# The first head group's preparation, spread over three engines

## The diff under test

For the first group alone the work is shared. ScalarE squares the q, k and v columns of each pair of tiles as soon as VectorE has copied them, into a part of `probs`, which is free there. VectorE sums the squares in two instructions instead of three: one for the first eight tiles, after the sixth copy, and one for the last eight, after the eighth. VectorE scales k and q; GpSimd scales v. Of the split, VectorE makes all casts of q and the first cast of k's first part; ScalarE makes k's other five. VectorE makes the subtractions as before. TensorE's first transpose also waits for GpSimd's scaling of v. The other groups stay as they are.

```diff
@@ -964,8 +964,9 @@
         s_rden = sem("rden"); s_rnu = sem("rnu"); s_heads = sem("heads"); s_head = sem("head")
         s_bqk = sem("big_qk"); s_bmax = sem("big_max"); s_bm = sem("big_m"); s_bneg = sem("big_neg"); s_btr = sem("big_tr"); s_bqT = sem("big_qT")
         s_stats = sem("stats"); s_mv = sem("mv"); s_var = sem("var"); s_root = sem("root"); s_x3 = sem("x3"); s_x3T = sem("x3T"); s_x3f = sem("x3f")
-        s_routing = sem("routing"); s_logits = sem("logits"); s_lgf = sem("logits_taken"); s_route = sem("route"); s_shift = sem("shift"); s_e = sem("exp_routing"); s_parts = sem("weights"); s_cT = sem("cT"); s_cTf = sem("cTf")
-
+        s_routing = sem("routing"); s_logits = sem("logits"); s_lgf = sem("logits_taken"); s_route = sem("route"); s_shift = sem("shift"); s_e = sem("exp_routing"); s_parts = sem("weights"); s_sq0 = sem("first_squares"); s_v0 = sem("first_v"); s_cT = sem("cT"); s_cTf = sem("cTf")
+
+        first_squares = probs[:].rearrange("p r h t -> p (r h t)")[:, 0:3 * TILES * GW].rearrange("p (w i c) -> p w i c", w=3, i=TILES)
         rows_of = lambda w: qkv[:, w].rearrange("p i (h d) -> p (i h) d", d=HD)
         inv_of = lambda w: inv[:, w * TILES * GH:(w + 1) * TILES * GH]
         per_head = lambda a: a.rearrange("p (x o) -> p x o", o=1).broadcast_to([P, TILES * GH, HD])
@@ -1008,6 +1009,9 @@
                 for n in range(2):
                     pool.affine_select(out=later_f[:, n, :], in_=later_f[:, n, :], compare_op=ALU.is_ge, fill=HIDE, base=0,
                                        pattern=[[1 - 2 * n, P]], channel_multiplier=2 * n - 1).then_inc(s_pads, 1)
+                pool.wait_ge(s_pads, 5)
+                pool.wait_ge(s_inv, 1)
+                pool.tensor_tensor(v_pad[:, 0].rearrange("p i h c -> p (i h) c")[:, :, 0:HD], rows_of(2), per_head(inv_of(2)), ALU.mult).then_inc(s_v0, 1)
                 pool.wait_ge(s_half, 4)
                 for c in range(CHUNKS):
                     tiles = slice(c * CT, (c + 1) * CT)
@@ -1028,7 +1032,16 @@
                 for b in range(0, 8, 2):
                     act.wait_ge(s_x2T, b + 1)
                     act.activation(xT[:, b // 4, (b % 4) * CHUNK:(b % 4 + 1) * CHUNK], banks[:, b, :], ACT.Copy).then_inc(s_x2f_act, 1)
+                for b in range(PROJ):
+                    act.wait_ge(s_qkv, b + 1)
+                    act.activation(first_squares[:, :, 2 * b:2 * b + 2, :], qkv[:, :, 2 * b:2 * b + 2, :], ACT.Square)\
+                       .then_inc(s_sq0 if b + 1 < PROJ else s_sq, 1 if b + 1 < PROJ else 3)
                 lengths(0)
+                for part in range(3):
+                    act.wait_ge(s_left, part) if part else act.wait_ge(s_unit, 3)
+                    for at, x in enumerate(K_PARTS):
+                        if x == part and (part or at != K_PARTS.index(0)):
+                            act.activation(k_slots[:, :, at * HD:(at + 1) * HD], rows_of(1), ACT.Copy).then_inc(s_slots, 1)
                 with act.Fori(0, GROUPS // 2) as gg:
                     for a in range(2):
                         g = gg * 2 + a
@@ -1172,10 +1185,40 @@
                 dve.wait_ge(s_pads, 5)
                 dve.tensor_copy(later[:], later_f[:]).then_inc(s_const, 1)
 
+                def first_lengths(half_of):
+                    if half_of:
+                        dve.wait_ge(s_sq, 3)
+                    else:
+                        dve.wait_ge(s_sq0, PROJ // 2)
+                    tiles = slice(half_of * TILES // 2, (half_of + 1) * TILES // 2)
+                    dve.tensor_reduce(ss[:].rearrange("p (w i h) -> p w (i h)", w=3, i=TILES)[:, :, half_of * TILES // 2 * GH:(half_of + 1) * TILES // 2 * GH],
+                                      first_squares[:, :, tiles, :].rearrange("p w i (h d) -> p w (i h) d", d=HD), AX_X, ALU.add)\
+                       .then_inc(s_ss if half_of else s_red, 1 if half_of else 2)
+
+                def first_units():
+                    dve.wait_ge(s_tau, 1)
+                    dve.tensor_tensor(rows_of(0), rows_of(0), per_head(inv_of(0)), ALU.mult).then_inc(s_unit, 2)
+
+                def first_slots(part):
+                    dve.wait_ge(s_left, part) if part else dve.wait_ge(s_unit, 3)
+                    for at, x in enumerate(Q_PARTS):
+                        if x == part:
+                            dve.tensor_copy(q_slots[:, :, at * HD:(at + 1) * HD], rows_of(0)).then_inc(s_slots, 1)
+                    if part == 0:
+                        at = K_PARTS.index(0)
+                        dve.tensor_copy(k_slots[:, :, at * HD:(at + 1) * HD], rows_of(1)).then_inc(s_slots, 1)
+
                 for b in range(PROJ):
                     take_projection(0, b, b)
-                for n in range(11):
-                    stage(0, 0, n)
+                    if b == PROJ // 2 + 1:
+                        first_lengths(0)
+                first_lengths(1)
+                stage(0, 0, 4)
+                first_units()
+                for part in range(3):
+                    first_slots(part)
+                    if part < 2:
+                        stage(0, 0, 7 + 2 * part)
                 for n in range(TURNS):
                     take_turn(0, 0, n, n % 8)
 
@@ -1315,6 +1358,8 @@
 
                     if n == 0:
                         pe.wait_ge(s_slots, (g + 1) * SLOT_WRITES)
+                        if type(g) is int:
+                            pe.wait_ge(s_v0, 1)
                     if n >= ring:
                         pe.wait_ge(s_trev, g * TURNS + n - ring + 1)
                     buf = (q_slots, k_slots)[n // 2 % 2]
```

## What the kernel has to compute

```python
T, C, H = 2048, 256, 16; D = C // H          # 16 heads of 16
q, k, v = (_l2norm((x @ w.T).reshape(B, T, H, D).transpose(0, 2, 1, 3)) for w in (wq, wk, wv))
scores = jnp.einsum('bhqd,bhkd->bhqk', q, k) * tau[0]
p = softmax(where(causal, scores, -inf), axis=-1)
out = jnp.einsum('bhqk,bhkd->bhqd', p, v)    # heads joined, * nu[0]
x = _layernorm(x + out)

def _l2norm(v): return v / (jnp.linalg.norm(v, axis=-1, keepdims=True) + 1e-8)
```

## Baseline

| | |
|---|---|
| time, median of 3 runs | 1706.15 us (1701.97 to 1707.42) |
| the profiled execution | 1702.97 us, span 1701.2 us |
| busy, share of the span | TensorE 80%, VectorE 61%, ScalarE 48%, GpSimd 35% |
| attention's start, 757 to 775 us: busy | TensorE 12.61, VectorE 7.53, ScalarE 0, GpSimd 0 us |
| 775 to 804 us: busy | TensorE 3.85, VectorE 26.57, ScalarE 1.65, GpSimd 0 us |
| 804 to 820 us: busy | TensorE 9.50, VectorE 7.40, ScalarE 3.08, GpSimd 0 us |
| a product of 128x1024 on GpSimd (128 of them, state space) | 2.36 us, mean |

### One profiled run, no edit

One profiled execution on the slowest core, in us unless ns is written; L12 is line 12 of the kernel. 1 busy time (PEld: TensorE's weight loads), 2 busy tenths in 40 slices (PEclk: granted clock), 3 DMA queues, 4 the chain that ended last, 5 costly groups with the idle time before them and its releaser, 6 DMA issues. The chain is left out here.

```text
span 1701.2 us, 21720 instructions
## 1 busy us (share of the span) xinstructions
PE 1365.9 (80%) x7405; PEld 779.6 (46%) x7405; DVE 1036.8 (61%) x1509; ACT 808.3 (48%) x1117; POOL 587.8 (35%) x462
## 2 busy tenths in 40 slices
PE   4267687888877888873899998989719999999997
PEld 2022132243224324462434344333218888888886
DVE  2378996988798897138362733622555545555446
ACT  3567557756673552210485764867512222222221
POOL 3277786668676555020000000000022323333233
PEclk8676578998897899886999998999859999999998
DMA  4143432433243331000000000000033122321121
GB/s 166 51 141 107 158 130 82 141 119 106 91 151 110 109 129 61 0 20 0 2 1 2 2 2 3 1 2 2 5 100 114 63 87 91 90 84 62 59 63 56
DMA packets 67341, 117.56 MB, mean 69 GB/s; under 512 B 7584, under 2 KB 17056, under 8 KB 67232
## 3 DMA queue, kind: packets, MB, share of 16 engines
q1 hardware_dynamic: 67232, 116.19, 20.6%
HBM read 109.61 MB, written 6.55 MB: 68 GB/s over the span
## 5 line engine op out<-in xcount | busy, mean ns | idle before, releaser
L1048 ACT ACTIVATE probs<-banks 128x1024 f32<-128x1024 f32 (+3 forms) x320 | 269.0, 894 | 151.3 <-PE banks L1362 99.2
L225 POOL TENSOR_TENSOR h<-h,c_rep 128x1024 f32<-128x1024 f32 x128 | 302.3, 2362 | 65.1 <-DVE h L541 57.4
L541 DVE TENSOR_TENSOR_SCAN h<-decay,h_last,banks 128x512 f32<-128x512 f32 x256 | 324.6, 1268 | 0.0
L305 ACT ACTIVATE decay<-decay,a_rep 128x512 f32<-128x512 f32 x256 | 177.5, 717 | 122.0 <-DMA decay<-step_sizes 121.3
L531 DVE TENSOR_TENSOR banks<-banks,b_rep 128x512 f32<-128x512 f32 x256 | 173.6, 679 | 93.3 <-PE banks L701 93.3
L1570 POOL TENSOR_TENSOR h_lo<-e_hid,h_hi 128x512 fp32r<-128x512 f32 x96 | 124.1, 1292 | 283.7 <-ACT h_hi L1594 283.7
L1586 ACT ACTIVATE silu<-banks 128x512 f32<-128x512 f32 x96 | 57.4, 598 | 311.7 <-PE banks L1703 311.7
L1359 PE MATMUL banks<-qT,kT 128*128 128x512 bf16 (+3 forms) x640 | 167.9, 361 | 33.6 <-issue 20.1
L1622 DVE TENSOR_TENSOR gu<-silu,banks 128x512 f32<-128x512 f32 x96 | 66.1, 688 | 188.5 <-PE banks L1703 187.5
L1015 POOL TENSOR_TENSOR a_rstd<-a_var,half 128x4 f32<-128x4 f32 x4 | 4.1, 1017 | 470.3 <-DVE a_var L1204 470.3
L701 PE MATMUL banks<-du_hi,pick 32*128 32x512 f32 x256 | 73.9, 579 | 109.7 <-DVE h L541 87.9
(11 more groups left out here) (229 smaller groups left out, 2368.1 us busy)
## 6 DMA issues: line engine op xcount, KB each, us to landing
decay<-step_sizes SPq DMA_DIRECT2D x256, 256.0 KB
c_ring<-routing_weights SPq DMA_DIRECT2D x64, 192.0 KB, 2.8
c_ring<-routing_weights SPq DMA_DIRECT2D x64, 128.0 KB, 2.9
gu_raw<-in_gu_wT_dram SPq DMA_DIRECT2D x8, 768.0 KB, 4.5
step_sizes<-v SPq DMA_DIRECT2D x4, 1024.0 KB, 4.9
c_ring<-routing_weights SPq DMA_DIRECT2D x64, 64.0 KB, 2.4
down_raw<-in_down_wT_dram SPq DMA_DIRECT2D x8, 384.0 KB, 5.2
x_tok<-in_x_dram SPq DMA_DIRECT2D x4, 512.0 KB, 7.8
```

The costliest lines, as they stand in the source:

```text
L225: pool.tensor_tensor(h[:, Q % HELD, j:j + 2, :], h[:, Q % HELD, j:j + 2, :], c_rep[:, c % 2:c % 2 + 1, :].broadcast_to([P, 2, CHUNK]), ALU ...
L305: act.activation(decay[:, K % DECAYS, :], decay[:, K % DECAYS, :], ACT.Exp, scale=a_rep[:, column(K)]).then_inc(s_exp, 1)
L541: dve.tensor_tensor_scan(h[:, Q % HELD, j, :], decay[:, K % DECAYS, :], banks[:, U + K % 4, :], h_last[:, column(K)], ALU.mult, ALU.add).t ...
L1048: act.activation(probs[:, u % RING, 2 * hp:2 * hp + 2, off:], banks[:, 2 * (w % 2):2 * (w % 2) + 2, off:], ACT.Exp).then_inc(s_exp, 1)
```

## Timing with the edit

About level: a run takes 0.26% less time than it did.

The changed kernel takes 1699.76 us (median of 20 runs, 1695.77 to 1706.61); the kernel before, in as many runs, 1703.18 us. The ratio is 0.9974, 95% interval 0.9965 to 0.9982: 4.4 us faster, with 3.1 to 6.0 us inside the interval. (It is not the ratio of the two medians, which lie 3.4 us apart; the two means lie 4.5 us apart.) That the time of 1699.1 us was met within 0.7 us is luck: it was reckoned as 7.0 us off 1706.15, the median of three runs of before, and with more runs that median lies 3 us lower, so a base that was too slow made up for a gain that was too large. The gain of 0.26% also falls on the less likely side of the forecast: within 0.3% had been given a chance of 0.28, faster by over 0.3% one of 0.66. The interval, 0.18 to 0.35%, reaches into both.

The account below looks back on a forecast made before the run. VectorE's back-to-back preparation was taken as the bound, TensorE waiting 28.91 us. Gains of 4.1, 1.22, 1.25, 0.5 and 0.25 us made 7.3, less 0.3 for signals: about 7.0 us, giving 1699.1 us, range 1694.5 to 1703.5.

Parts of the forecast that it names:

- the squares leave VectorE's chain: First group's preparation: squares on ScalarE beside the projection and half the sums early, to gain about 4.1 of 7.5 us.
- The delay of the last projection: Early half of the sums delays the seventh copy, and the last projection waiting for it, by about 1.05 us.
- v on GpSimd: Scaling v, 1.22 us, leaves VectorE for GpSimd, which has about 10 us before anything waits for it.
- The casts on ScalarE: In the split's three parts, casts shared with ScalarE at 0.99 us a pass, to gain 1.25, 0.5 and 0.25 us.
- signals between engines: Hand-overs between engines in the preparation, to take some 0.3 us off the summed gain of 7.3 us.
- The way to a slower kernel: ScalarE writes slots' 16-element pieces at say 4 us a cast: 12.5 us lost, about 1713 us; slower had chance 0.06.
- what leaves VectorE's chain comes off the end: Time saved before the first transposes shortens the whole, provided ScalarE and GpSimd keep pace and the attention loop starts earlier.

## Review

### Why the gain came, and why it was smaller than predicted

The prediction named 7.0 us and its direction was right; 4.4 us were measured (interval 3.1 to 6.0), and 5.69 us up to the first transpose. One term of its sum had the wrong sign: taking the scaling of v off VectorE was to gain 1.22 us and cost 0.60.

- **The main cause, as predicted: the squares leave VectorE's chain.** VectorE prepared the first head group alone, with TensorE waiting 28.91 us for it. Squares on ScalarE during the projection, and half of the sums ahead of the last copies, were reckoned to gain 4.1 us, and gained 4.31 in the changed kernel. With this part alone in the kernel before, the first transpose came 4.34 us earlier and the kernel ran at 0.9982 (0.9973 to 0.9990) of before, which is 3.1 of the 4.4 us.
- **The delay of the last projection, a little smaller than predicted.** The early sums were to push it back by 1.05 us; it moved by 0.83 (its matmul came 11.69 us after the first projection's before, 12.52 after).
- **The step that failed: v on GpSimd was counted as 1.22 us off VectorE's chain, and cost 0.60.** The prediction asked only whether GpSimd would be done in time, not whether its product could run beside VectorE's. It could not: GpSimd's scaling of v took 1.93 us from 783.59, and VectorE's scaling of k, begun 0.05 us later, was busy for 2.96 us in place of 1.22, up to 1.08 us after GpSimd's end, which is about the length of its own pass. VectorE lost 1.74 us to be rid of a product that took it 1.14 us from its start to the next. With v scaled on VectorE again, k's scaling took 1.22 us and the first transpose came 0.74 us earlier than with the change. With v on GpSimd but moved beside the transposes, where VectorE copies from PSUM, k's scaling took 1.22 us, the copies kept 0.69 us, and the first transpose came 1.72 us earlier: 7.41 us ahead of before, against the 7.0 predicted. The Trainium skill has the rule, on the page "SBUF — State Buffer", section "Who interferes with whom": a VectorE instruction with two SBUF inputs contends with a GpSimd instruction that reads SBUF, and whichever issues first holds the shared ports for its whole length. The trace agrees: the one begun first kept its 1.93 us, and the two were over 3.01 us after that start, near the 3.15 us of both lengths one after the other.
- **The casts on ScalarE, as predicted.** A cast there was to take 0.99 us and took 1.00 (two in 2.00; the single one 1.06); the three parts of the split, of six, four and two casts, gained 1.20, 0.50 and 0.28 us where 1.25, 0.5 and 0.25 were said. The 0.3 us taken off the sum for signals between engines came from no row; the hand-overs to and from ScalarE in this stretch took 0.03 to 0.10 us each and are inside the gains measured. The way to a slower kernel, ScalarE writing the slots' short pieces far more slowly, didn't occur.
- **From the stretch to the whole.** That what leaves VectorE's chain comes off the end, as the prediction had it, holds for the changed kernel within what can be measured: 5.69 us lie in the interval of 3.1 to 6.0. With the casts alone moved to ScalarE it was not seen: 1.96 us earlier at the first transpose, and a time of 1.0000 (0.9989 to 1.0011) of before. Whether a microsecond of such a gain is regularly lost behind the stretch, or only hidden, stays open: in six profiles the attention loop, the same code in all, took 421.89 to 424.31 us with no order by kernel. The first transposes are one place where a little was given back: after 28.91 and 22.39 us in which TensorE idled they began at the lower level of its clock (granted clock 0.50, that is 1.2 GHz, and 1.00 from 804 us on, in both profiles), and three rounds ran so with the change (1.86 to 1.91 us) where two did before (1.86 and 1.69; the third took 1.06). From the first transpose to the first exponential 16.41 us passed before and 16.74 with the change.

### What to carry to other kernels

When work moves from one engine to another, price not only the instruction on its new engine but what it will run beside: a GpSimd product next to VectorE products with both inputs in SBUF cost more than it saved, and the same product next to VectorE's copies out of PSUM lengthened nothing that the trace shows. In a profile the loss doesn't show as a wait: look for a row of which the shape has a known price and the duration is too long, and see what the other engine did in that time. The largest gain here came from starting a step before its input was complete (squares tile by tile, sums in two halves), at the price of 0.83 us on the last projection.

### What the runs showed of the hardware that was not expected

The held-up VectorE instruction is booked as busy (2.96 us with no idle time ahead), so VectorE's busy share hides it: VectorE's busy time in the span went from 1036.8 to 1030.5 us, with 1.74 us of the rest being a wait in disguise.

The price could have been read before the change, at two places of the trace of the kernel before. Near the start of the span (timeline of all engines, 40 to 53 us) a VectorE subtraction of 128x1024, the shape of the scaling of k, with both inputs from `h`, meets a GpSimd sum on other tiles:

```profile
43.51 2.34 POOL L246 TENSOR_TENSOR cv<-cv,taps 128x512 f32<-128x512 f32 x1 [0.17 <-POOL cv L246]
...
44.65 2.28 DVE L630 TENSOR_TENSOR h<-h 128x1024 f32<-128x1024 f32 x1
...
49.06 1.21 DVE L630 TENSOR_TENSOR h<-h 128x1024 f32<-128x1024 f32 x1
```

It takes 2.28 us beside GpSimd and ends 1.08 us after GpSimd's instruction, as the scaling of k does in the changed kernel; alone it takes 1.21. The two engines share no tile here, so it is not a common tile that holds VectorE up. In the expert stage (timeline of all engines, 1404 to 1407 us):

```profile
1404.27 1.29 POOL L1570 TENSOR_TENSOR h_lo<-e_hid,h_hi 128x512 fp32r<-128x512 f32 x1 [3.21 <-ACT h_hi L1594]
...
1404.50 0.69 DVE L1622 TENSOR_TENSOR gu<-silu,banks 128x512 f32<-128x512 f32 x1 [2.90 <-PE banks L1703]
...
1405.31 0.80 DVE L1627 TENSOR_TENSOR e_hid<-gu,c_ring 128x512 f32<-128x512 f32 x1
```

VectorE's product with one factor in PSUM (`banks`) lies wholly inside GpSimd's instruction and takes 0.69 us, as all 96 of its kind do. The next one, of the same shape with both factors in SBUF, begins before GpSimd's end and takes 0.80. Its 96 take 0.69 to 1.53 us, and the 94 that overlap a GpSimd instruction end 0.54 to 0.56 us after it.

A GpSimd product of 128x1024 with per-head factors took 1.93 us, beside the 2.36 us of the products in the state-space stage and 1.22 us for the same work on VectorE; it was the same 1.93 us whether VectorE was held up by it or not.
